# Index loads and table stores of a graph kernel cut into 96 rows and two single rows, bias work moved ahead of the weights

## The edit

With `EVEN = 96`, each of the three index loads becomes one transfer of 96 rows on SyncE's queue and two transfers of a single row on ScalarE's. Each of the three stores of tables becomes one of 96 rows and one of two rows. The three loads of the bias row are issued before ScalarE waits for the indices; the two loads of a bias on all rows keep their place behind the weights and get a semaphore of their own. VectorE splits the bias row before it waits for the weights, and its `bias_vk` subtraction moves behind the statistics of steps 0 and 1. ScalarE issues the copy of the low bias part before its wait for the weights.

```diff
-        FIRST = (TILES - 1) * P
+        EVEN = TILES // 16 * 16
+        FIRST = EVEN * P
...
             for raw, given, at in RAW:
-                sp.dma_start(raw[0:TILES - 1, :], given[at:at + FIRST].rearrange("(t p) -> t p", p=P))\
+                sp.dma_start(raw[0:EVEN, :], given[at:at + FIRST].rearrange("(t p) -> t p", p=P))\
                     .then_inc(s_raw, 16)
             load_x(0)
-            sp.wait_ge(s_raw, 96)
+            sp.wait_ge(s_raw, 144)
...
-                sp.dma_start(table.rearrange("(t p) -> t p", p=P), raw).then_inc(s_tables, 16)
+                at = table.rearrange("(t p) -> t p", p=P)
+                sp.dma_start(at[0:EVEN, :], raw[0:EVEN, :]).then_inc(s_tables, 16)
+                sp.dma_start(at[EVEN:TILES, :], raw[EVEN:TILES, :]).then_inc(s_tables, 16)
...
             for raw, given, at in RAW:
+                act.dma_start(raw[EVEN:EVEN + 1, :],
+                              given[at + FIRST:at + FIRST + P].rearrange("(t p) -> t p", t=1)).then_inc(s_raw, 16)
                 act.dma_start(raw[TILES - 1:TILES, 0:LAST_EDGES - at],
-                              given[at + FIRST:E].rearrange("(t p) -> t p", t=1)).then_inc(s_raw, 16)
-            act.wait_ge(s_raw, 96)
+                              given[at + FIRST + P:E].rearrange("(t p) -> t p", t=1)).then_inc(s_raw, 16)
+            for k, given in enumerate((bq, bk, bs)):
+                act.dma_start(bias_row[:, k * D:(k + 1) * D], given.rearrange("(a b) -> a b", a=1))\
+                    .then_inc(s_bias_in, 16)
+            act.wait_ge(s_raw, 144)
             for w, given in (...):
                 act.dma_start(w, given.rearrange("(c p) d -> p c d", p=P)).then_inc(s_weights, 16)
-            for k, given in enumerate((bq, bk, bs)):
-                act.dma_start(bias_row[:, k * D:(k + 1) * D], given.rearrange("(a b) -> a b", a=1))\
-                    .then_inc(s_bias_in, 16)
-            act.dma_start(bias_vk[:, :], bv[:].partition_broadcast(P)).then_inc(s_bias_in, 16)
-            act.dma_start(bias_k_all, bk[:].partition_broadcast(P)).then_inc(s_bias_in, 16)
+            act.dma_start(bias_vk[:, :], bv[:].partition_broadcast(P)).then_inc(s_bias_all, 16)
+            act.dma_start(bias_k_all, bk[:].partition_broadcast(P)).then_inc(s_bias_all, 16)
...
+            act.wait_ge(s_bias_zero, 2)
+            act.wait_ge(s_bias_cut, 3)
+            act.dma_start(bias2[1:2, :].bitcast(F32), bias_low.bitcast(F32)).then_inc(s_bias2, 16)
             act.wait_ge(s_weights, 16 * 5)
...
-            act.wait_ge(s_bias_zero, 2)
-            act.wait_ge(s_bias_cut, 3)
-            act.dma_start(bias2[1:2, :].bitcast(F32), bias_low.bitcast(F32)).then_inc(s_bias2, 16)
...
+            dve.wait_ge(s_bias_in, 48)
+            dve.tensor_copy(bias_high, bias_row[:, :]).then_inc(s_bias_cut, 1)
+            dve.wait_ge(s_bias_cut, 2)
+            dve.tensor_tensor(bias_low, bias_row[:, :], bias_high.bitcast(F32), ALU.subtract).then_inc(s_bias_cut, 1)
             dve.wait_ge(s_weights, 16 * 5)
...
-            dve.wait_ge(s_bias_in, 80)
-            dve.tensor_copy(bias_high, ...)     # the same two operations as above
-            dve.wait_ge(s_bias_cut, 2)
-            dve.tensor_tensor(bias_low, ...)
-            dve.tensor_tensor(bias_vk[:, :], bias_vk[:, :], bias_k_all, ALU.subtract).then_inc(s_bias_vk, 1)
             edge_statistics(0)
...
             shifts(1)
+            dve.wait_ge(s_bias_all, 32)
+            dve.tensor_tensor(bias_vk[:, :], bias_vk[:, :], bias_k_all, ALU.subtract).then_inc(s_bias_vk, 1)
```

More of the change, by code:

```diff
@@ L267, in build @@
         s_bias_in = sem("bias_row_loaded")
+        s_bias_all = sem("bias_on_all_rows_loaded")
         s_bias_cut = sem("bias_parts_ready")
@@ L384, in build @@
         out_rest = out[FULL * GROUP:N, :].rearrange("(p j) d -> p j d", j=RJ)
-        FIRST = (TILES - 1) * P
+        EVEN = TILES // 16 * 16
+        FIRST = EVEN * P
+        assert TILES - EVEN == 2
         RAW = ((raw_dst, dst, 0), (raw_next, dst, 1), (raw_src, src, 0))
@@ L426, in _ @@
             load_x(1)
-            sp.wait_ge(s_tables, 80)
+            sp.wait_ge(s_tables, 128)
             sp.wait_ge(s_flag, 1)
@@ L718, in _ @@
             dve.memset(ones2[0:2, :].bitcast(F32), 1.0).then_inc(s_bias_cut, 1)
-            dve.wait_ge(s_raw, 96)
+            dve.wait_ge(s_raw, 144)
             dve.tensor_scalar(table_f[:, 0, :], raw_dst[:, :], APART, None, ALU.mult).then_inc(s_scaled, 1)
@@ L1012, in _ @@
                     .then_inc(s_w_low, 1)
-            dve.wait_ge(s_bias_in, 80)
-            dve.tensor_copy(bias_high, bias_row[:, :]).then_inc(s_bias_cut, 1)
-            dve.wait_ge(s_bias_cut, 2)
-            dve.tensor_tensor(bias_low, bias_row[:, :], bias_high.bitcast(F32), ALU.subtract).then_inc(s_bias_cut, 1)
-            dve.tensor_tensor(bias_vk[:, :], bias_vk[:, :], bias_k_all, ALU.subtract).then_inc(s_bias_vk, 1)
             edge_statistics(0)
```

## The computation

```python
h = jnp.maximum(_layernorm(x), 0.0)                  # x is 50000 x 256
q, k, v = h @ Wq + bq, h @ Wk + bk, h @ Wv + bv      # seen as (n, 8, 32)
e = edge_attr @ We                                   # 12500 x 256, no bias
k_j, v_j, q_i = k[src] + e, v[src] + e, q[dst]
alpha = jnp.sum(q_i * k_j, axis=-1) / sqrt(32)
ex = jnp.exp(alpha - segment_max(alpha, dst)[dst])
alpha = ex / segment_sum(ex, dst)[dst]
out = segment_sum(v_j * alpha[:, :, None], dst) + h @ Ws + bs
return x + out
```

## The kernel as it stood

| | |
|---|---|
| median of 3 runs | 894.1 us |
| the profiled execution | 894.23 us |
| its span in the profile | 892.4 us |
| PE (TensorE matmul) busy | 836.8 us, 94% |
| DVE (VectorE) busy | 792.3 us, 89% |
| PE in the chain that ended last | 90% of the span |
| raw indices used first (DVE) | at 10.67 us |
| first gather on POOL (GpSimd) | at 16.45 us |
| weights used first | at 19.24 us |
| first product of a step (PE) | at 32.03 us |

### Profiler output for the unedited kernel

One profiled execution on the slowest core, in us unless ns is written; L12 is line 12 of the kernel. 1 busy time (PEld: TensorE's weight loads), 2 busy tenths in 40 slices (PEclk: granted clock), 3 DMA queues, 4 the chain that ended last, 5 costly groups with the idle time before them and its releaser, 6 DMA issues.

```text
span 892.4 us, 17483 instructions
## 1 busy us (share of the span) xinstructions
PE 836.8 (94%) x6321; PEld 789.0 (88%) x6321; DVE 792.3 (89%) x1839; ACT 542.6 (61%) x1166; POOL 602.5 (68%) x508
## 2 busy tenths in 40 slices
PE   0599999999999999999999999999999999999971
PEld 0589999999999999999999999999999999999950
DVE  2798989999999999999999998998999999989872
ACT  1466766666666666666666666666676666666610
POOL 3555557776776776776776777777777777777454
PEclk9999999999999999999999999999999999999975
DMA  5355566665666676667667667677677676676553
GB/s 156 123 185 175 166 193 176 181 199 174 199 190 185 197 206 176 197 197 190 194 200 191 191 190 206 188 196 201 189 202 191 192 193 197 198 186 190 135 97 39
DMA packets 74262, 161.33 MB, mean 181 GB/s; under 512 B 13997, under 2 KB 39712, under 8 KB 74176
## 3 DMA queue, kind: packets, MB, share of 16 engines
q1 hardware_dynamic: 44132, 109.74, 38.5%
q0 software_dynamic: 28352, 48.89, 24.1%
q10 hardware_dynamic: 1692, 1.58, 0.6%
HBM read 98.29 MB, written 64.30 MB: 182 GB/s over the span
## 4 chain that ended last, share of the span: by engine, by line
PE 90%; DVE 4%; DMA 2%; issue 1%; POOL 1%; ACT 1%; SPq 0%; DVEq 0%; POOLq 0%
PE ps_y L1154 20%; PE ps_kv L1169 10%; PE ps_y L1159 10%; PE ps_hT L1142 10%; PE ps_y L1161 5%; PE ps_kv L1191 5%; PE ps_kv L1174 5%; PE ps_q L1169 5%; PE ps_sums L1200 5%; PE ps_hT_edge L1114 5%; PE ps_q L1174 3%; PE ps_kv L1194 3%; PE ps_e L1132 2%; PE ps_q L1179 1%; PE ps_kv L1183 1%
## 5 line engine op out<-in xcount | busy, mean ns | idle before, releaser
L515 POOL DMA_INDIRECT x_edge<-in_x,tile_rows x196 | 205.0, 1046 | 183.9 <-PE ps_e L1132 125.4
L639 ACT ACTIVATE normed<-x_in,shift,rstd 128x256 f32<-128x256 f32 x391 | 221.6, 592 | 0.0
L1154 PE MATMUL ps_y<-w_qs_high,hT_high 128*128 128x256 f32 (+1 forms) x782 | 218.7, 302 | 0.0
L1154 PE MATMUL ps_y<-w_qs_low,hT_high 128*128 128x256 f32 (+1 forms) x782 | 202.5, 281 | 0.0
L529 POOL DMA_INDIRECT out_rows<-final,tile_rows x98 | 160.2, 1635 | 34.8 <-issue 20.5
L860 DVE TENSOR_TENSOR hT_low<-ps_hT,hT_high 128x512 fp32r<-128x512 f32 x196 | 133.6, 682 | 32.4 <-ACT hT_high L659 30.7
L1159 PE MATMUL ps_y<-w_qs_high,hT_low 128*128 128x256 f32 (+1 forms) x782 | 155.5, 280 | 0.0
L507 POOL TENSOR_TENSOR rstd<-var_eps,minus_half 128x6 f32<-128x6 f32 x98 | 133.0, 1357 | 28.7 <-DVE var_eps L882 23.8
L1154 PEld LDWEIGHTS ps_y<-w_qs_high,hT_high 128*128 128x128 f32 (+1 forms) x782 | 147.9, 189 | 0.0
L1154 PEld LDWEIGHTS ps_y<-w_qs_low,hT_high 128*128 128x128 f32 (+1 forms) x782 | 147.9, 189 | 0.0
L897 DVE TENSOR_TENSOR x_in<-ps_y,x_in 128x512 f32<-128x512 f32 x196 | 133.1, 679 | 15.4 <-PE ps_y L1161 15.1
(11 more groups left out here) (157 smaller groups left out, 1773.6 us busy)
## 6 DMA issues: line engine op xcount, KB each, us to landing
x_in<-in_x SPq DMA_DIRECT2D x97, 512.0 KB, 6.1
out_rows<-x_in SPq DMA_DIRECT2D x97, 512.0 KB
dst_row<-dst_table SPq DMA_DIRECT2D x98, 64.0 KB, 5.1
x_edge<-in_x,tile_rows POOLq DMA_INDIRECT x196, 5.5
e_in<-in_edge_attr,tile_rows POOLq DMA_INDIRECT x98, 4.9
out_rows<-final,tile_rows POOLq DMA_INDIRECT x98
final<-dst_table SPq DMA_DIRECT2D x7, 56.0 KB
x_in<-in_x SPq DMA_DIRECT2D x1, 336.0 KB, 6.3
```

The costliest lines, as they stand in the source:

```text
L515: pool.indirect_dma_start(out=to, out_offset=None, in_=table[:, :], in_offset=bass.IndirectOffsetOnAxis(ap=tile_rows[:, n, k:k + 1], axis= ...
L639: done = act.activation(normed[0:p, j, :], x_in[n % XR][0:p, j, :], ACT.Relu, scale=rstd[r][0:p, 2 + j:3 + j], bias=shift[r][0:p, 2 + j:3 ...
L1154: pe.matmul(at, hT[pair][:, k, c, 0:p], w_qs[part][:, c, D:2 * D], start=c == 0 and part == 0, stop=False)
```

## Timing with the edit

| | before | after |
|---|---|---|
| median | 894.18 us (893.13 to 895.5, 6 runs) | 890.09 us (889.57 to 892.22, 6 runs) |
| profiled execution | 894.23 us | 890.18 us |
| its span | 892.4 us | 888.4 us |

What follows compares the result with a forecast made beforehand. The prediction took the steps to be bound by TensorE (94% busy, 90% of the chain of waits), with only the start-up changed: 894.1 - 4.8 (earlier indices) = 889.3 us, range 887.0 to 891.5 us.

Steps and rivals of the forecast that it cites:

- The estimate of 5.9 us for the indices: Start-up: VectorE first uses the indices at 5.9 us, 4.8 us earlier, after small and bias loads on ScalarE's queue.
- The step that the gathers carry the gain to the first products: Start-up behind the indices: row numbers and GpSimd's successive gathers, to step 1's last, landing 6.67 us after issue, move with them.
- strongest counter-case: Step 1's gathers meet denser weights, x and table loads; 6.67 us grow to about 11.5, time stays 894 us (within 0.2%: 0.06).
- The bias work: VectorE before step 1's last gather: 1.9 us taken out only lengthens the 2.35 us wait, bringing nothing by itself.
- A shift that stays whole: All 98 steps: what the start-up saves, 4.8 us, should shift every step by as much.
- The sum: Whole kernel: 894.1 us less 4.8 us from earlier indices gives 889.3 us.

## Afterwards

### Why the prediction was right, and where its terms were off

**The cause.** The 4.1 us come from the index loads. Each had 97 rows, and such a transfer went through one DMA engine. The prediction read 24 GB/s at a DMA share of 0.08 (1.3 of 16 engines) between 4 and 8 us; the last 0.2 us of that window already hold x, and up to 7.5 us it is 22 GB/s at 0.07, or 1.1 engines. With 96 rows the share is 0.58 at 111 GB/s while the index rows move (2.4 to 4.0 us), and VectorE has the indices at 6.09 us, not 10.67 us. With the loads alone recut, the kernel took 890.27 us against 895.07 us of the kernel before on the same chip (ratio 0.9940, 0.9927 to 0.9954); with the rest of the change and the old loads it took 895.3 us (ratio 1.0004, 0.9995 to 1.0013).

**What sets the number of engines.** The prediction only said that 97 rows use about one engine and 96 all 16. The row count itself was varied: 89 rows, which is prime like 97, gave 894.38 us with the indices at 10.36 us; 91 rows, 7 times 13, gave 890.43 us with the indices at 6.39 us. The Trainium skill states the rule, on the page "DMA: Bandwidth & Descriptors", section "Why a DMA increments its semaphore by 16 and not by 1": the transfer is split over the largest number up to 16 that divides the slowest dimension of both sides. By that rule 97 and 89 rows get 1 engine, 91 get 13, 96 get 16, and the 98 rows of the stores get 14; all these runs agree with it. The packet records of the traces give the numbers. Each transfer ends with packets of 4 bytes: a load of 97 or of 89 rows has one of them, a load of 91 rows 13, one of 96 rows 16, the load of x with its 128 partitions 16, and the small transfers of 8 rows, 6 rows and 1 row have 8, 6 and 1. Read as one for each engine, these are the numbers of the rule, and the 1.1 engines of the loads of 97 rows bear the reading out. For the stores of 98 rows they were not counted.

**The estimate of 5.9 us for the indices.** They came at 6.09 us, 4.58 us earlier where 4.8 us had been forecast. As the prediction said, the last to land is now a short transfer on ScalarE's queue: issued at 3.03 us, it holds the chain for 3.04 us. The first load of x is moved in the same time (up to 437 GB/s between 4.8 and 5.4 us); whether x is what delays the short transfer, no run separates.

**The path behind the indices.** The step that the gathers carry the gain to the first products held. The last gather of step 1 is issued at 19.92 us, 4.63 us earlier than before (24.55), and the statistics that wait for it start 4.29 us earlier. It took 7.01 us to land, not 6.67 us. That is the direction of the stretch which the prediction named as its strongest counter-case, and its size is 0.34 us, not the 4.8 us which that case needed: the denser packing of weights, x and tables cost little. The weights, which the prediction moved forward by 4.8 us, are issued 4.57 us earlier (6.09 against 10.66 us) and used 6.12 us earlier (13.12 against 19.24 us); the chain does not pass through them.

**The bias work.** The prediction gave it nothing by itself, and that is what the kernel without the new loads showed. Its further sentence, that the move keeps VectorE from becoming the limit, was wrong: with the loads alone recut and the bias work in its old place, VectorE went from the bias work straight into the statistics of step 0 and still waited 2.26 us for the gather of step 1, and the first product started no later than after the whole change (27.36 against 27.64 us). There is more room on VectorE than was claimed.

**A shift that stays whole.** The prediction let one shift run through all 98 steps. In the profiles the lead is not constant. The first product of step 0 leads by 4.39 us (27.64 against 32.03), that of step 1 by 3.44 us (39.84 against 43.28), and the span ends 4.0 us shorter. The loss of 0.95 us in step 0 was not foreseen; 0.85 us of it are slow matmuls. Four groups of matmuls of step 0 and the first product of step 1 in the kernel before, then the same after, with the first product of step 0 ahead, from the timeline:

```profile
37.38 0.89 PE L1174 MATMUL ps_kv<-w_kv_high,hT_edge_low 128*128 128x512 f32 x2
...
38.22 0.28 PE L1191 MATMUL ps_kv<-w_e_high,eT_high 128*128 128x256 f32 x1
38.34 0.28 PE L1191 MATMUL ps_kv<-w_e_low,eT_high 128*128 128x256 f32 x1
...
41.04 0.60 PE L1114 MATMUL ps_hT_edge<-ident,edge_normed 128*128 128x128 f32 x4
...
43.28 0.36 PE L1169 MATMUL ps_q<-w_qs_high,hT_edge_high 128*128 128x256 f32 x1
```

```profile
27.64 0.55 PE L1178 MATMUL ps_q<-w_qs_high,hT_edge_high 128*128 128x256 f32 x1 [0.35 <-ACT hT_edge_high L654]
...
33.09 1.05 PE L1183 MATMUL ps_kv<-w_kv_high,hT_edge_low 128*128 128x512 f32 x2
...
34.16 0.41 PE L1200 MATMUL ps_kv<-w_e_high,eT_high 128*128 128x256 f32 x1
34.37 0.41 PE L1200 MATMUL ps_kv<-w_e_low,eT_high 128*128 128x256 f32 x1
...
37.60 0.60 PE L1123 MATMUL ps_hT_edge<-ident,edge_normed 128*128 128x128 f32 x4
...
39.84 0.36 PE L1178 MATMUL ps_q<-w_qs_high,hT_edge_high 128*128 128x256 f32 x1
```

The same matmuls follow each other at 0.12 us before and at 0.21 us after. From the first of the two last products of `w_kv` (37.38 and 33.09 us) to the transposes shown it is 3.66 us before and 4.51 us after, hence the 0.85 us. That this belongs to the change is not shown, and two profiles speak against it. In the kernel with the loads alone recut, the first product of step 1 (38.92 us) led by 4.36 us, and in the changed kernel with its loads cut at 91 rows, which has all the rest of the change, it led by 4.34 us (38.94 us). How the lead grows again from 3.44 to 4.0 us over the steps was not traced; single executions of one kernel differ by as much.

**The sum.** 889.3 us had been forecast and 890.09 us came, inside the range of 887.0 to 891.5 us. The saving was sized 0.7 us above the measured one (4.8 against 4.1): 0.2 us at the landing of the indices and 0.3 us at the landing of the gather stand in the profiles, and the rest is within the scatter of the runs (the six before span 2.4 us). With the loads alone recut, 4.8 us were saved (895.07 to 890.27 us), so a size error of the sum is not certain.

### What to carry to other kernels

Look at the row count of every transfer on the path: a prime such as 97 or 89 sends it through one engine, while 96, or even the odd 91, spreads it, so cut the remainder off into a small transfer of its own. Look for such transfers in the stretches where the DMA share is under 0.1 while all engines wait, and mind that one also holds the queue behind it (the load of x took 2.25 us to issue from 4.92 us on and began to move at 7.8 us; after the change it took 0.43 us). Work that is moved out from in front of a wait for something else buys nothing: find what ends the wait and make that come earlier.

### What the runs showed of the hardware

- A transfer on one engine moved rows of 512 bytes at about 22 GB/s (4.0 to 7.5 us, 97 rows), some 23 ns a row (512 B over that rate). The rate of 24 GB/s between 4 and 8 us includes the first packets of x.
- The issue of a transfer can hold the sequencer: the third load took 2.58 us of issue time with 97 rows and 2.46 us with 89, but 0.38 us with 91 and 0.43 us with 96.
- A transfer on one engine held back one engine's share of the transfer on 16 that was issued behind it. In the packet records of the kernel before, 15 of the 16 closing packets of the first load of x stand between 9.6 and 9.9 us and the last at 11.4 us, 1.3 us behind the closing packet of the last index load (10.1 us). After the change all 16 stand by 6.0 us.
- At the start of the steps TensorE ran for some time at half speed. Products of 256 columns began 0.21 us apart, which is 1.2 GHz (an estimate: 256 columns over 0.21 us), and later 0.12 us apart, the level of 2.4 GHz; the column of the granted clock says 1.00 in both stretches. The turn came about 38 us into the span in the kernel before and about 35 us after the change, that is 6 and 8 us behind the first product of step 0, with TensorE at work without a wait from 34.0 us on in the kernel before and from 29.7 us on after the change. The Trainium skill, on the page "TensorE: Matmul & The Clock Gate", section "Part 1: The HAM clock gate (the "warmup" mystery)", says that the point of this turn varies by about half a microsecond either way from run to run. No run here tests that, as each kernel has one profile; between these two kernels the distance from the first product differs by some 2 us.
